# Scatter in pairs, row stores issued by SyncE, and a last layer without turning its weights or its result

## What was changed

- The scatter of the last two chunks waits for the pair before the last one, and not for the last pair: two pairs are in flight.
- `store_rows`, the write of a tile's result to `expert_rows`, is issued by SP and no longer by POOL, at the same place in the common list of steps.
- The last layer's weights are laid out by the launch, so the 19 transpositions of 128x128 blocks on PE go, with their copies for the blocks that aren't split in two parts. Two loads stand for ten.
- The output is stored as features by tokens. The transpositions of each chunk on PE (`om`) and the copies on ACT (`yo`) go, the store reads `ut`, which has four buffers and not two, and the launch turns the result.

```diff
@@ stages of turn_weights
-        for n in range(5):
-            yield stage("tw", n, takes=[(RR, "tw", (n,), ("tw_lo" if n in PARTS else "tw_hi", n))], after=[("up", "s", NS - 1, 3), ("load_late",)])
-            if n in PARTS:
-                yield stage("twl", n)
+        for n in range(3):
+            yield stage("tw", n, after=[("up", "s", NS - 1, 3), ("load_late",)])
+            yield stage("twl", n)
@@ stages of channel
-        yield stage("mix5", c, takes=[(UT, "ut", (c,), ("o_tp", c))], after=[("ract", c)])
+        yield stage("mix5", c, takes=[(UT, "ut", (c,), ("store", c))], after=[("ract", c)])
         yield stage("ux", c)
-        yield stage("om", c, takes=[(BK, "o_bk", (c,), ("yo", c))])
-        yield stage("yo", c, takes=[(YO, "yo", (c,), ("store", c))])
         yield stage("store", c)
@@ tensor
-        def tw(n):
...
-                m = pe.transpose(bank("tw", n)[:, 128 * k:128 * k + 128], win[:, k0 + k, :], ident)
...
-        def om(c):
-            w.wait_ge(*at("ux", c))
...
-            for k in range(4):
-                m = pe.transpose(bank("o_bk", c)[:, 128 * k:128 * k + 128], ut[slot["ut", c]][:, 128 * k:128 * k + 128], ident)
-            m.then_inc(sems["o_tp"], 1)
@@ scalar
         def tw(n):
             k0, kn = TURN[n]
-            src = bank("tw", n)[:, 0:128 * kn]
-            w.wait_ge(*at("tw_tp", n))
...
+            w.wait_ge(ld_w1, 32)
+            act.activation(WLH[:, k0:k0 + kn, :], win[:, k0:k0 + kn, :], ACT.Copy).then_inc(sems["tw_hi"], 1)
...
-        def yo_(c):
...
-            act.activation(yo[k][:, :], bank("o_bk", c), ACT.Copy).then_inc(sems["yo"], 1)
@@ gpsimd
         def scatter(c, k):
...
-                w.wait_ge(scattered[(k - 1) % 2], 64 * c + 32 * ((k + 1) // 2))
+                w.wait_ge(scattered[(k - (c < C1)) % 2], 64 * c + 32 * ((k + (c < C1)) // 2))
...
-        def store_rows(t):
-            w.wait_ge(*at("ev", "t", t))
-            n = rows(t)
-            row = pool.value_load(EI[0:1, 1, t:t + 1], min_val=0, max_val=E * CAP)
-            pool.dma_start(XD[bass.ds(row, n), :].rearrange("(p k) d -> p (k d)", k=n // 128), YT[t % 3][:, 0:n]
-                           ).then_inc(rows_out[t % 3], 16)
@@ sync
         def load_late():
...
+            sp.dma_start(win[:, :, :], i["parted"]).then_inc(ld_w1, 16)
+            sp.dma_start(WL[:, :, :], i["whole"]).then_inc(ld_w1, 16)
...
+        def store_rows(t):
+            w.wait_ge(*at("ev", "t", t))
+            n = rows(t)
+            row = sp.value_load(EI[0:1, 1, t:t + 1], min_val=0, max_val=E * CAP)
+            sp.dma_start(XD[bass.ds(row, n), :].rearrange("(p k) d -> p (k d)", k=n // 128), YT[t % 3][:, 0:n]
+                           ).then_inc(rows_out[t % 3], 16)
+
         def store(c):
-            k = slot["yo", c]
-            w.wait_ge(*at("yo", c))
-            sp.dma_start(od[c], yo[k][:, :].rearrange("p (k d) -> p k d", k=4)).then_inc(stored[k], 16)
+            k = slot["ut", c]
+            w.wait_ge(*at("ux", c))
+            sp.dma_start(out[:, CH * c:CH * c + CH], ut[k][:, :]).then_inc(stored[k], 16)
```

More of the change, by code:

```diff
@@ L105 @@
     "scatter": ("POOL", 2.3, None), "plan_tiles": ("DVE", 4.3, None), "plan_bias": ("DVE", 2.8, None),
-    "plan_rows": ("DVE", 2.8, None), "fetch": ("SP", 3.2, None), "load_late": ("SP", 5.0, None), "tw": ("PE", 0.4, None),
+    "plan_rows": ("DVE", 2.8, None), "fetch": ("SP", 3.2, None), "load_late": ("SP", 5.0, None), "tw": ("ACT", 0.55, None),
     "up": ("PE", 0.858, None), "down": ("PE", 0.888, None), "ev": ("DVE", 0.6, None),
@@ L118 @@
     "rm": ("PE", 0.858, None), "kact": ("ACT", 1.16, None), "ract": ("ACT", 0.49, "sigmoid"), "v1m": ("PE", 0.858, None),
-    "mix5": ("DVE", 0.784, None), "ux": ("POOL", 1.23, None), "om": ("PE", 0.436, None), "yo": ("ACT", 0.478, None),
+    "mix5": ("DVE", 0.784, None), "ux": ("POOL", 1.23, None),
     "store": ("SP", 0.1, None),
@@ L181 @@
     "GpHjGtHnHtHrHrHrHrHtHtG5HvHuHuHuHwHwHvHvHvHvHxHxHxH0HyHxHyHyHzH0H1H1HzHyG6HrH2HzHzH1HzH4H2H3H2H1H4H3H3H2HvHzH3H5H5H5G7H6"
-    "H3H6H6H7H5H7H8H8G2H6H7H7H9H9H9GnH7H9H+H+G3H-H+H+H-H-H3H7G4H-GxH-G5G0G6H-GyGyGyGyGyGy"
+    "H3H6H6H7H5H7H8H8G2H6H7H7H9H9H9GnH7H9H+H+G3H-H+H+H-H-H3H7G4H-GxH-G5G0G6H-GyGyGyGy"
 )
@@ L192 @@
     "A-BLA1A3BLA1AtBXA2A-BXBDA2BCAtAtAVAtBLBLBMBXBDBEBEBMBBBjBXBLAtBBA3BCA4BLA4BLBBBBAhAuBXBCBLBuBXBXBXBjBBBCBLBLAuBDBDBjBXBX"
[L193 to L196, removed]
+    "BLBLAVBLAtAtBCBDBEBYBEBjBjBYAhBEBPBPBjBNBNAhBOBjBjBOBXBXBXBXA4BjBjBNAhBXBjBjBOAiAtBPBFBFA5BNBFBjAtBOBjAVBjBXBXBXBFBjBFBF"
+    "BjA5BXAhAiBXBQBjBjBNBOBbA5BPBPAtBQAhBZBZBkBkBFBQBbBjBjBjBcBaBaBZBQBQA5BFBZBZBjBjBjBRBcBRA5A5BjBjBaBjBRBaBFBbBcBjBcBaBnBn"
+    "BoBoBlBlBmBmBbBbBcBdBlBmBmA5BlA5BRA5BRBnBnBoBlBdBdBmBRBnBoBoBRBRBdBFBpBdBFBdA5BpBpA5AhBRBFBpBGBSBdBpBdBdBdA6BGBRBpBpBpBd"
+    "BdA6BFA5AtBRBRBSBpBFBFBeBpA5A5BRBeBpBRBqAhBqBRBpBdBdA5BpBpBdBp"
 )
@@ L341 @@
     "cmb": "cmb", "fin": "fin1", "fin_bk": "fin2", "moe_x": "fin3", "cen": "lc",
-    "tw_tp": "tw", "tw_hi": "tw", "tw_lo": "twl",
+    "tw_hi": "tw", "tw_lo": "twl",
     "z_mm": "zd", "d_mm": "zd", "z": "rec", "A": "rec", "Bz": "scan", "hs": "scan",
@@ L346 @@
     "mix0": "mix0", "mixk": "mix1", "k_mm": "km", "r_mm": "rm", "k_act": "kact", "r_act": "ract",
-    "v1_mm": "v1m", "u": "mix5", "ux": "ux", "o_tp": "om", "yo": "yo",
+    "v1_mm": "v1m", "u": "mix5", "ux": "ux",
 }
@@ L622, in schedule @@
     GOT = Ring(range(GB))
-    SZ, SD, BZ, HF, KK, RA, UT, YO, ON, XP = (Ring(range(n)) for n in (4, 4, 3, 6, 3, 2, 2, 2, 2, 3))
+    SZ, SD, BZ, HF, KK, RA, UT, ON, XP = (Ring(range(n)) for n in (4, 4, 3, 6, 3, 2, 4, 2, 3))
     def mixer(c):
@@ L711 @@
     NROW += _k
-TURN = ((0, 3), (3, 4), (7, 4), (11, 4), (15, 4))
+TURN = ((0, 3), (3, 4), (7, 4))
 NAMES = ["L1_attn_w_ln_z", "L1_attn_w_dt", "L1_attn_w_yact", "L1_attn_w_y", "L1_ffn_W_r", "L1_ffn_W_k", "L1_ffn_W_v"]
@@ L736, in program @@
     rows_in = [sem(f"rows_in{k}") for k in range(2)]
-    stored = [sem(f"stored{k}") for k in range(2)]
+    stored = [sem(f"stored{k}") for k in range(4)]
     zeroed, own_dve, own_act = sem("zeroed"), sem("own_dve"), sem("own_act")
@@ L826, in program @@
     gates = sb("gates", [128, 8 * CH])
-    win = gates[:, 0:19 * 128].rearrange("p (k d) -> p k d", k=19)
+    win = gates[:, 0:11 * 128].rearrange("p (k d) -> p k d", k=11)
     mab = sb("mab", [128, 2, 4])
@@ L865, in program @@
     hf, fa = [sb(f"hf{k}", [128, CH]) for k in range(6)], GF
-    ut = [sb(f"ut{k}", [128, CH]) for k in range(2)]
-    yo = [sb(f"yo{k}", [128, CH]) for k in range(2)]
+    ut = [sb(f"ut{k}", [128, CH]) for k in range(4)]
     xh, xl = ([sb(f"{n}{k}", [128, CH], R) for k in range(3)] for n in ("xh", "xl"))
@@ L877, in rounded @@
         return xh[k][:, :], xl[k][:, :]
-    od = out.rearrange("b s d -> (b s) d").rearrange("(c k p) d -> c p k d", k=4, p=128)
     def scratch(s):
@@ L1193, in fin2 @@
             m.then_inc(sems["fin_bk"], 1)
-        def tw(n):
[L1196 to L1200, removed]
-                m = pe.transpose(bank("tw", n)[:, 128 * k:128 * k + 128], win[:, k0 + k, :], ident)
-            m.then_inc(sems["tw_tp"], 1)
         def zd(c):
@@ L1206, in zd @@
             w.wait_ge(*at("xh", c, "g"))
-            w.wait_ge(*at("tw_lo", 0))
+            w.wait_ge(*at("tw_lo", 2))
             for use, k in (("z", 0), ("d", 1)):
@@ L1228, in ym @@
             w.wait_ge(*at("hs", c))
-            w.wait_ge(*at("tw_hi", 1))
+            w.wait_ge(ld_w1, 32)
             for e in prior["y_bk", c]:
@@ L1236, in fam @@
             w.wait_ge(*at("xl", c, "h"))
-            w.wait_ge(*at("tw_lo", 3))
+            w.wait_ge(*at("tw_lo", 2))
             for e in prior["fa_bk", c, k]:
@@ L1246, in fm @@
             w.wait_ge(*at("xl", c, "h"))
-            w.wait_ge(*at("tw_lo", 2))
+            w.wait_ge(*at("tw_lo", 1))
             for e in prior["f_bk", c, k]:
@@ L1255, in mom @@
             w.wait_ge(*at("hf", c, k))
-            w.wait_ge(*at("tw_hi", 4))
+            w.wait_ge(ld_w1, 32)
             for e in prior["mo", c]:
@@ L1281, in v1m @@
             pe.matmul(bank("v1", c), wl["L1_ffn_W_v"], kk[slot["kk", c]][:, :], start=True, stop=True).then_inc(sems["v1_mm"], 1)
-        def om(c):
-            w.wait_ge(*at("ux", c))
-            for e in prior["o_bk", c]:
-                w.wait_ge(*at(*e))
-            for k in range(4):
-                m = pe.transpose(bank("o_bk", c)[:, 128 * k:128 * k + 128], ut[slot["ut", c]][:, 128 * k:128 * k + 128], ident)
-            m.then_inc(sems["o_tp"], 1)
         do = {"fill": fill, "silu_t": silu_t, "modmm": modmm, "vecs": vecs, "ldt": ldt, "lc": lc, "ln_var": ln_var, "rms_var": rms_var,
               "pjm": pjm, "spm": spm, "vm": vm, "mxm": mxm, "mxt": mxt, "atm": atm, "pv": pv, "nrt": nrt, "stt": stt, "wom": wom,
-              "rtm": rtm, "htt": htt, "dpm": dpm, "xt": xt, "up": up, "down": down, "fin2": fin2, "tw": tw,
```

(51 more changed lines are left out.)

## What the kernel has to compute

```python
x = L0_attn_x
...
h = _layernorm(x, axis=-1) * (1 + ca) + sa
x = x + ga * _L0_attn_ref(h, ...)        # rms norm, 16 heads, causal softmax, w_o
h = _layernorm(x, axis=-1) * (1 + cb) + sb
x = x + gb * _L0_ffn_ref(h, ...)         # 8 experts of 128 -> 512 -> 128, top 2, one shared expert, gelu
...
h = _layernorm(x, axis=-1) * (1 + ca) + sa
x = x + ga * _L1_attn_ref(h, ...)        # gated recurrence (z, dt, y), then a 128 -> 512 -> 128 gated block
h = _layernorm(x, axis=-1) * (1 + cb) + sb
# _L1_ffn_ref: token shift, then
r = jax.nn.sigmoid(jnp.einsum('btc,dc->btd', xr, W_r))
k_act = jnp.square(jax.nn.relu(jnp.einsum('btc,dc->btd', xk, W_k)))
out = r * jnp.einsum('btc,dc->btd', k_act, W_v)
x = x + gb * out
```

## The kernel as it stood

| | |
|---|---|
| median of 3 timed executions | 692.84 us (689.39 to 694.08) |
| profiled execution | 686.2 us, span 684.6 us |
| busy share of PE, DVE, ACT, POOL | 94%, 63%, 70%, 58% |
| PE busy in 360 to 420 us | 56.33 us, granted clock 0.97 |
| PE busy in 420 to 480 us | 56.79 us, granted clock 1.00 |
| PE busy in 480 to 520 us | 37.47 us, granted clock 1.00 |
| PE busy in 520 to 670 us | 146.60 us, granted clock 1.00 |
| PE waiting for others in 480 to 680 us | 6.8 us in all, longest 1.4 us |
| store_rows on POOL (L2082) | 39 times, 21.6 us busy |

### Profiler output for the unedited kernel

How to read it: one execution, slowest core, us unless ns; L and a number is a source line. 1 busy time by engine, 2 the same in 40 slices (tenths; PEclk the granted TensorE clock), 3 DMA queues, 4 the chain that set the end, 5 groups by cost and what they waited for, 6 DMA issues and landing times.

```text
span 684.6 us, 11622 instructions
## 1 busy us (share of the span) xinstructions
PE 641.7 (94%) x3699; PEld 437.7 (64%) x3699; DVE 433.8 (63%) x999; ACT 479.7 (70%) x763; POOL 394.3 (58%) x558
## 2 busy tenths in 40 slices
PE   7998999999998989999998999998989999999994
PEld 5565556655555646479887999976565664555642
DVE  3675676687879788653633644203668788777762
ACT  4866797887988777586443555643989887978563
POOL 5436377578878887813442455255677677725353
PEclk9998999999999999999999999999999999999998
DMA  9067750000000000068775587710111111000003
GB/s 247 4 237 281 261 215 9 21 11 19 18 21 15 26 26 20 28 197 266 250 250 181 178 250 246 215 43 27 34 31 30 31 28 28 12 0 16 16 1 93
DMA packets 46183, 66.45 MB, mean 97 GB/s; under 512 B 6753, under 2 KB 29114, under 8 KB 46122
## 3 DMA queue, kind: packets, MB, share of 16 engines
q1 hardware_dynamic: 39856, 52.62, 24.5%
q0 software_dynamic: 6208, 13.07, 5.9%
q10 hardware_dynamic: 58, 0.02, 0.0%
HBM read 37.31 MB, written 27.85 MB: 95 GB/s over the span
## 4 chain that ended last, share of the span: by engine, by line
PE 34%; POOL 10%; issue 9%; DVE 5%; DMA 4%; ACT 2%; POOLq 1%; SPq 1%; DVEq 0%; ACTq 0%
PE PS L1183 7%; POOL got L2097 4%; PE PS L1259 3%; PE PS L1163 2%; DMA got<-expert_rows,IU 2%; POOL H L2028 2%; PE PS L975 2%; PE PS L981 1%; PE PS L987 1%; PE PS L1170 1%; POOL xl L2034 1%; POOL expert_rows L2069 1%; PE PS L1171 1%; PE PS L1172 1%; PE PS L1083 1%
## 5 line engine op out<-in xcount | busy, mean ns | idle before, releaser
L1923 ACT ACTIVATE GF<-PS,XN 128x256 f32<-128x256 f32 (+1 forms) x156 | 68.3, 455 | 59.4 <-PE PS L1163 28.3
L2069 POOL DMA_INDIRECT expert_rows<-five,IU x64 | 63.5, 992 | 42.0 <-DMA expert_rows<-five,IU 21.0
L2097 POOL DMA_INDIRECT got<-expert_rows,IU x64 | 64.3, 1004 | 39.0 <-DMA got<-expert_rows,IU 21.7
L1183 PE MATMUL PS<-WE,GF 128*128 128x128 f32 x568 | 83.6, 277 | 1.4 <-ACT GF L1923 1.4
L1401 DVE TENSOR_REDUCE MX<-PS 128x4 f32<-128x896 f32 (+2 forms) x96 | 61.3, 685 | 27.3 <-PE PS L1046 27.0
L1183 PEld LDWEIGHTS PS<-WE,GF 128*128 128x128 f32 x568 | 75.5, 193 | 3.1 <-ACT GF L1923 2.0
L1884 ACT ACTIVATE PA<-PS 128x1024 f32<-128x1024 f32 x64 | 64.9, 1039 | 10.4 <-PE PS L1067 10.1
L2058 POOL TENSOR_SCALAR_AFFINE_SELECT PA<-PA 128x256 f32<-128x256 f32 x128 | 50.9, 427 | 13.6 <-ACT PA L1884 13.5
L2028 POOL TENSOR_SCALAR H<-xc,MOD 128x256 f32<-128x256 f32 x56 | 32.5, 588 | 39.0 <-DVE xc L1366 38.5
L2082 POOL DMA_DIRECT2D expert_rows<-YT x39 | 21.6, 555 | 54.4 <-issue 34.2
L1163 PE MATMUL PS<-XS,WE 128*128 128x256 f32 (+1 forms) x192 | 47.1, 357 | 4.6 <-DVE XS L1648 4.6
(11 more groups left out here) (337 smaller groups left out, 1748.2 us busy)
## 6 DMA issues: line engine op xcount, KB each, us to landing
WE<-in_experts SPq DMA_DIRECT2D x39, 512.0 KB
expert_rows<-five SPq DMA_DIRECT2D x16, 1024.0 KB, 9.0
XT<-expert_rows SPq DMA_DIRECT2D x32, 128.0 KB
expert_rows<-YT POOLq DMA_DIRECT2D x32, 128.0 KB
BD<-in_L_ffn_down_b SPq DMA_DIRECT2D x39, 64.0 KB
PA<-in_L_attn_x SPq DMA_DIRECT2D x8, 256.0 KB, 5.2
out<-yo SPq DMA_DIRECT2D x8, 256.0 KB, 2.4
expert_rows<-five,IU POOLq DMA_INDIRECT x64
```

The source lines that it names most:

```text
L1183: m = pe.matmul(bk[:, b], g[:, b], wd[:, k, :], start=(k == 0 and t == 0), stop=(k == 3 and t == blocks - 1))
L1923: act.activation(GF[slot["gf", kind, u, k]][:, 0:n], bank("up", kind, u, k)[:, 0:n], ACT.Gelu, bias=bias).then_inc(sems["gelu"], 1)
L2069: pool.indirect_dma_start(out=XD[:, :], out_offset=bass.IndirectOffsetOnAxis(ap=IU[:, c, n, k:k + 1], axis=0), in_=HT[c % 2][:, k, :], in_ ...
L2097: pool.indirect_dma_start(out=got[b][n][:, k, :], out_offset=None, in_=XD[:, :], in_offset=bass.IndirectOffsetOnAxis(ap=IU[:, c, n, k:k + ...
```

## Timing with the edit

New time over old: 1.0082, so slower.

The changed kernel takes 696.17 us (median of 20 executions, 690.50 to 700.83) against 690.12 us for the kernel before (median of 20, 685.37 to 694.67). The ratio is 1.0082 with a 95% interval of 1.0054 to 1.0110: slower by about 6 us. The profiled executions are further apart than the medians: the one before took 686.2 us, the one after 699.36 us (span 697.6 us). Part of that is not of the change. The four late ones (317.8 to 319.0 us) have a granted clock of 0.88 to 0.90 between 30 and 100 us, the four early ones (313.6 to 314.0 us) 0.95 to 1.00, long before anything that the change touches. So stretches are measured from that first result on.

The account below looks back on a forecast made before the run. TensorE was taken to bound the kernel nearly everywhere the change acts, 98% busy between 520 and 670 us. Gains of 4.5 + 2.3 + 4.6 + 1.4 = 12.8 us, less 2 us, left about 11 us: 682 us, range 675 to 689 us.

Parts of the forecast that it names:

- 2 us for SyncE: Taken off the gains because SyncE issues a store beside each fetch near the end of the tiles, and for new small waits.
- The strongest way to the other side: Stores at 1 us each on SyncE break the fetches' 2.86 us pace; 39 stores delay tiles by up to 20 us: 700 us.
- The scatter, 4.5 us: Before 362.69 us TensorE stands still 4.64 us; with two pairs in flight scatters end well before 355 us, gaining 4.5 us.
- The weights, 2.3 us: Last layer's weights: the 19 transposed blocks on TensorE, about 2.3 us in all, go.
- The result, 4.6 us in the full stretch: Output chunks: seven transpositions of 0.66 us each lie where TensorE is full; removing them gains 4.6 us.
- The tail term: At the kernel's end, the last chunk's transposition and copy, 0.66 and 0.60 us with a 0.11 us gap, leave the path: 1.4 us.
- the band that had 0.05: Whole kernel: the case that the change makes it slower by over 1%, chance 0.05.

## Afterwards

### Why the prediction was wrong

The prediction was 682 us with a range of 675 to 689 us: 12.8 us of gains less 2 us for SyncE. The kernel was slower by 6 us, at 696 us (696.17 against 690.12 us, ratio 1.0082).

**The main cause, and the step that failed: 2 us for SyncE.** The change moved the store of each tile's result from GpSimd to SyncE, which also fetches each tile's weights and rows. A store adds a register load and an issue to each fetch, 1.11 us from the issue of the tile's rows to that of the store. Fetches could come as close as 2.86 us apart before, and rounds of fetch and store come about 4.0 us apart after, while TensorE wants a tile each 3.43 us and at the end, where tiles are narrow, each 1.9 us. With the stores put back on GpSimd and the rest kept, the kernel took 682.62 us, ratio 0.9893 to the kernel before against 1.0082 for the change: the move costs 1.9%, 13 us. In the profiles it is 17.6 us of the tiles' time (145.2 against 127.6), 11.5 of them in the last eleven of the 39 tiles, less 2.4 us that come back after the last tile. That it is SyncE's time and no transfer was shown by a kernel with the stores on GpSimd and two dummy register loads per tile on SyncE: 701.14 us, the tiles 145.6 us. The dummy step's wait alone, without the loads, took 684.04 us.

**The strongest way to the other side was this very one** (a store costs SyncE 1 us, fetches can't keep their pace: 700 us), and it was right in mechanism; with the stores moved to SyncE and nothing else changed the kernel took 700.42 us. Its figure of up to 20 us for 39 stores followed from no sum, and that the time came out so near is luck in part: it set the store against fetches 2.86 us apart and not against the 3.43 us of a tile. The cost per tile could have been had from the trace of the kernel before. Ahead of the first results, fetches there followed each other freely in 2.69 us (297.13, 299.82, 302.51 and 305.20 us): 0.53 us from one issue to the next, which leaves 0.55 us for each of the two register loads (2.69 less three times 0.53, halved). One more of each makes a round of about 3.8 us, an estimate from these rows, and more than 3.43. A round has to be compared with the pace of its consumer. SyncE may run six tiles ahead of TensorE, one for each buffer. What is above the consumer's pace comes off this lead once per tile, and it ran out eleven tiles before the end, ahead of the narrow tiles that need one each 1.9 us.

The Trainium skill, DMA: Bandwidth & Descriptors, section Issuing engines are not separate DMA queues, says that starting DMAs on several engines only saves the sequencer's time to initiate them, "which is usually small relative to the DMA itself". The runs here agree that transfers gain nothing from a second issuing engine: a tile's rows landed 3.3 us after their issue with everything on SyncE and 3.8 us with the stores on GpSimd. One issue of about 0.53 us is small beside that, too. But transfers overlap and issues on one engine do not, so in this stage the sum counts: three loads, a store and three register loads make a round of about 4.0 us. The same page, section Latency and other measured facts, puts a `tensor_load` at a floor of about 600 ns; the trace of the changed kernel has 0.57 us from one register load of a fetch to the next (430.21 to 430.78 us), which agrees to within 0.03 us.

**The scatter, 4.5 us.** The mechanism held and the size was too small. The prediction had the last scatter end earlier and the tiles behind it start earlier. Two pairs of scatters in flight instead of one, with the stores on GpSimd and the new layout in both kernels, took the tiles' time from 133.9 to 127.6 us, 6.3 us, and the ratio from 1.0003 to 0.9893. The wait of 4.64 us ended, and VectorE's waits for result buffers fell from 10.5 to 1.0 us. The last scatter is issued 44.7 us behind the first tile's result in the kernel before, 34.8 us with two pairs in flight and the stores on GpSimd, and 26.5 us in the changed kernel. There it bought little: up to the 17th tile 61.6 us against 63.3 us before and 56.6 us with the stores on GpSimd, and that is SyncE's time again, as it is 61.5 us with the stores on GpSimd and the dummy register loads on SyncE.

**The weights, 2.3 us.** This failed. Sixteen of the 19 transposed blocks, 2.07 us, stood in a stretch that VectorE bounds, and the new list of steps there also lacks eight `fill` matmuls of 1.06 us that only kept TensorE busy. With the weights and the result laid out by the launch and nothing else, TensorE waited there 3.26 us for VectorE instead of 1.0. It went on 0.3 us earlier, but its granted clock over ten us fell from 1.00 to 0.83, and the stretch from the 17th to the 18th tile's result got 1.1 us longer.

**The result, 4.6 us in the full stretch and 1.4 us in the tail.** This failed too. The prediction took the transposition of each chunk's result off TensorE and counted it back one for one. From the first to the last chunk's sum on GpSimd (`ut`) TensorE was busy for 72.83 of 75.33 us before, 97%, and after for 69.41 of 74.40 us. So 3.4 us of work went, and 0.9 us of time (1.1 us with the new layout alone: 74.19 us). The rest became waits: after, TensorE waits in this stretch for VectorE's mixing (1.0 us), for GpSimd's low part `xl` (0.7), for ScalarE's `kk` (0.6) and for VectorE's `hf` (0.4). The Trainium skill, Perfetto Trace Analysis, section Identifying the Most-Contended Engine, says that the busy share of matmuls is not a good measure of how near TensorE is to its roofline, since pipelined matmuls look smaller in the trace, and looks at the weight loads' share instead: 40.73 of the 75.33 us here, 54%. Pipelining is not what kept the time here, though; the waits for other engines are.

The tail term had the wrong end of the chain. From the end of the last sum on GpSimd to the end of the span, the kernel with the transposition and the copy behind it takes 8.2 us (676.40 to 684.6) and the one without them also 8.2 us (676.09 to 684.3). With the stores on SyncE it is 5.7 us, and again the same with both (691.49 to 697.2) and without them (691.91 to 697.6). What closes the kernel runs beside the last transposition, copy and store, and is as long without them: in the kernel before the last store's bytes have moved by about 679.9 us, and with the new layout alone by about 677.8 us, well ahead of the end in both.

**The chances.** Slower by 0.8% lies within 1%, which had 0.18, while 0.77 stood on a gain of over 1%. That was too much for a sum in which an engine of unchecked load got 39 more pieces of work: with that move alone the kernel was slower by 1.6%, in the band that had 0.05.

### What to carry to other kernels

When work moves to an engine that looks idle, add up that engine's whole round per tile, register loads included, and set it against the pace of the fastest part of its consumer. With a shorter round than that the work cost next to nothing here; with a longer one every tile takes the difference off the lead, and a gain elsewhere in the stage is eaten too. And before work taken off TensorE is counted as gain, look at what ends the next wait: a stretch 97% busy gave back a quarter, and one where VectorE was last gave back nothing and lost some clock.

### What the runs showed of the hardware that was not expected

- The end of the program depends on which engine issues the tiles' stores, over 200 us earlier. From GpSimd's last sum to the end are 8.2, 8.1, 8.2, 8.2 and 8.2 us in the five profiles with those stores on GpSimd, and 5.7 us in each of the three with them on SyncE. Two pairs of these kernels differ in nothing but that engine. So 2.5 us of what the change gained after the tiles is this. Why was not tried; other work that the engines do in closing is not in the rows.
- Taking work off TensorE, transpositions and `fill` matmuls alike, lowered its granted clock behind the gap: an idle time of 3.26 us instead of 1.0 us, and the ten us around it at 0.83 instead of 1.00. In the changed kernel the wait there is 5.1 us, and the clock between 380 and 391 us is 0.69.
- The eight profiles reach the first tile's result at one of two levels: 314.0, 314.0, 314.0 and 313.6 us, or 318.6, 319.0, 317.8 and 318.2 us. The granted clock between 30 and 100 us goes with it (0.95, 1.00, 1.00 and 1.00 against 0.90, 0.88, 0.90 and 0.90), in work that none of the kernels changes. One profile of each kernel, read from its start, would have charged the change with 4.6 us that aren't its own.
